# Layer-norm variances as one row per 128 tokens, spread to all partitions by four transfers

## The diff under test

The variance matmul is cut into four of 128 tokens each. Each writes 32 partitions of the first 128 columns of its bank, so quarter q of the tokens stands on partitions 32q to 32q+31. ScalarE's log and exp work on this 128x128 square, in a tile `inv` of its own. Four transfers on SyncE's queue read one row of each quarter and write it to all 128 partitions of `rstd`, 64 KB each. VectorE's scale and affine stand four parts after the variance instead of two. The banks that hold the centred values are kept for two parts more.

```diff
+SPREAD = 4
+QUARTERS = TOK // P
+REP = P // QUARTERS
...
-                    life = (var - part) % (PARTS * STEPS) + 2.5
+                    life = (var - part) % (PARTS * STEPS) + SPREAD + 0.5
...
+        inv = sb("inv", [P, P])
...
+                    for _, kind, layer, c, which in jobs_in(part, 2):
+                        if kind == "var" and exists(i, c):
+                            n = norm_no(i, layer, c, which)
+                            sp.wait_ge(rstd_done, n + 1)
+                            for q in range(QUARTERS):
+                                sp.dma_start(rstd[:, q * P:(q + 1) * P],
+                                             inv[q * REP:q * REP + 1, :].unsqueeze(1).to_broadcast([1, P, P])).then_inc(rstd_spread, 16)
...
-                    nc.tensor.matmul(dst[:], average[:], square[:], start=True, stop=True).then_inc(ready[kind], 1)
+                    for n in range(QUARTERS):
+                        last = nc.tensor.matmul(dst[n * REP:(n + 1) * REP, 0:P], average[:, 0:REP], square[:, n * P:(n + 1) * P],
+                                                start=True, stop=True)
+                    last.then_inc(ready[kind], 1)
...
-                    after(act, scaled, mine - 1)
-                    nc.scalar.activation(rstd[:], src[:], ACT.Ln, bias=eps_ln).then_inc(done[kind], 1)
+                    after(act, rstd_spread, line(mine, 16 * QUARTERS, -16 * QUARTERS))
+                    nc.scalar.activation(inv[:], src[:, 0:P], ACT.Ln, bias=eps_ln).then_inc(done[kind], 1)
...
-                nc.scalar.activation(rstd[:], rstd[:], ACT.Exp, scale=-0.5).then_inc(rstd_done, 1)
+                after(act, scaled, n)
+                nc.scalar.activation(inv[:], inv[:], ACT.Exp, scale=-0.5).then_inc(rstd_done, 1)
...
-                dve.wait_ge(rstd_done, n + 1)
+                dve.wait_ge(rstd_spread, line(n, 16 * QUARTERS, 16 * QUARTERS))
...
-                norms(i, PARTS * r, 2, scale)
+                norms(i, PARTS * r, SPREAD, scale)
                 stage(i, r, 4, rden2_of)
-                norms(i, PARTS * r + 1, 2, scale)
-                norms(i, PARTS * r, 2, affine)
-                norms(i, PARTS * r + 1, 2, affine)
+                norms(i, PARTS * r + 1, SPREAD, scale)
+                norms(i, PARTS * r, SPREAD, affine)
+                norms(i, PARTS * r + 1, SPREAD, affine)
...
-                norms(i, PARTS * r + 2, 2, scale)
-                norms(i, PARTS * r + 2, 2, affine)
+                norms(i, PARTS * r + 2, SPREAD, scale)
+                norms(i, PARTS * r + 2, SPREAD, affine)
```

More of the change, by code:

```diff
@@ L311, in build @@
         rstd_done = sem("rstd_done")
+        rstd_spread = sem("rstd_spread")
         affine_done = sem("affine_done")
```

## The computation

```python
def layernorm(x, g, b, eps=1e-05):
    mu = x.mean(-1, keepdims=True)
    var = ((x - mu) ** 2).mean(-1, keepdims=True)
    return (x - mu) / jnp.sqrt(var + eps) * g + b

def transformer_layer(bmask, query, key, values, apply_pos, p):
    k, q, v = ...                      # projections, 8 heads of 16
    att = attention(q, k, v, ...)      # two softmaxes, the first gives a distance decay
    q2 = concat(att) @ p['oW'].T + p['ob']
    x = layernorm(query + q2, p['ln1_g'], p['ln1_b'])
    if apply_pos:
        ff = jax.nn.relu(x @ p['w1'].T + p['b1']) @ p['w2'].T + p['b2']
        x = layernorm(x + ff, p['ln2_g'], p['ln2_b'])
    return x

y = transformer_layer(1, ctx, ctx, ctx, True, P(0))
x = transformer_layer(1, x, x, x, False, P(1))
x = transformer_layer(0, x, x, y, True, P(2))
```

## The kernel as it stood

| | before |
|---|---|
| median of 3 runs | 1357.26 us (1357.04 to 1359.8) |
| span of the profiled execution, beside the 1357.26 us of the timed runs | 1356.1 us |
| VectorE busy | 1233.0 us, 91% |
| TensorE matmul busy | 1159.5 us, 86% |
| ScalarE busy | 1041.3 us, 77% |
| GpSimd busy | 888.0 us, 65% |
| transfers kx from kh, 384 of 32 KB | median 1.9 us from issue to landing |

### One profiled run, no edit

One profiled execution on the slowest core, in us unless ns is written; L12 is line 12 of the kernel. 1 busy time (PEld: TensorE's weight loads), 2 busy tenths in 40 slices (PEclk: granted clock), 3 DMA queues, 4 the chain that ended last, 5 costly groups with the idle time before them and its releaser, 6 DMA issues.

```text
span 1356.1 us, 23994 instructions
## 1 busy us (share of the span) xinstructions
PE 1159.5 (86%) x6731; PEld 585.6 (43%) x6825; DVE 1233.0 (91%) x2105; ACT 1041.3 (77%) x1889; POOL 888.0 (65%) x993
## 2 busy tenths in 40 slices
PE   2678798989899888989999998988989998998866
PEld 1244344444444444444444444444444444444432
DVE  5678999999999999999999999999999999999561
ACT  2557788887888888787888878788887878887652
POOL 3647777666677766776776766776776766767260
PEclk9878999998999999999999999999999999999977
DMA  5000000100000010000000010000000000000000
GB/s 127 17 16 16 25 16 17 28 12 23 20 26 16 16 30 8 23 23 23 15 22 24 8 31 15 23 17 21 23 15 25 13 23 24 16 9 8 12 13 8
DMA packets 45153, 28.91 MB, mean 21 GB/s; under 512 B 10344, under 2 KB 38716, under 8 KB 45116
## 3 DMA queue, kind: packets, MB, share of 16 engines
q1 hardware_dynamic: 40464, 26.89, 7.5%
q10 hardware_dynamic: 4652, 1.57, 0.7%
HBM read 10.87 MB, written 4.98 MB: 12 GB/s over the span
## 4 chain that ended last, share of the span: by engine, by line
DVE 54%; issue 18%; PE 17%; ACT 5%; POOL 3%; DVEq 1%; SPq 1%; DMA 1%; POOLq 0%; ACTq 0%
DVE W L789 13%; DVE W L772 13%; DVE neg L793 7%; DVE neg L757 7%; DVE E L764 5%; DVE normed L822 3%; PE psJ L507 3%; PE psJ L516 2%; PE psO L461 2%; PE psS L435 2%; POOL tree L943 2%; PE psJ L393 2%; DVE rden L782 2%; DVE att L811 1%; PE psJ L501 1%
## 5 line engine op out<-in xcount | busy, mean ns | idle before, releaser
L951 POOL TENSOR_TENSOR W<-W,decay 128x512 f32<-128x512 f32 x192 | 243.8, 1270 | 209.0 <-DVE W L772 209.0
L943 POOL TENSOR_TENSOR tree<-E 128x256 f32<-128x256 f32 x192 | 204.3, 1064 | 123.2 <-ACT E L588 123.2
L772 DVE TENSOR_TENSOR_SCAN W<-E,keep 128x512 f32<-128x512 f32 x192 | 258.4, 1346 | 5.2 <-ACT E L588 5.2
L943 POOL TENSOR_TENSOR tree<-tree 128x128 f32<-128x128 f32 (+1 forms) x384 | 232.2, 605 | 30.1
L789 DVE SCALAR_TENSOR_TENSOR W<-W,raw 128x512 f32<-128x512 f32 x192 | 230.9, 1202 | 9.9 <-ACT W L610 9.9
L958 POOL TENSOR_TENSOR W<-W,rden 128x512 f32<-128x512 f32 x192 | 202.1, 1052 | 51.1 <-DVE rden L782 49.8
L435 PE MATMUL psS<-kx,kh 128*64 128x512 f32 x768 | 215.0, 639 | 17.4 <-DMA kx<-kh 2.9
L461 PEld LDWEIGHTS psO<-vx,PT 128*64 128x64 f32 x3072 | 161.3, 143 | 107.5 <-issue 99.5
L588 ACT ACTIVATE E<-E 128x512 f32<-128x512 f32 x192 | 120.8, 629 | 92.6 <-DVE E L764 91.6
L461 PE MATMUL psO<-vx,PT 128*64 128x34 f32 x3072 | 183.2, 232 | 5.1 <-ACT PT L616 2.5
L599 ACT ACTIVATE W<-W,small 128x512 f32<-128x512 f32 x192 | 138.1, 719 | 45.4 <-POOL W L958 43.1
(11 more groups left out here) (101 smaller groups left out, 1716.7 us busy)
## 6 DMA issues: line engine op xcount, KB each, us to landing
kx<-kh SPq DMA_DIRECT2D x384, 32.0 KB, 1.9
xin<-in_ctx SPq DMA_DIRECT2D x16, 256.0 KB, 2.9
xin<-in_x SPq DMA_DIRECT2D x16, 256.0 KB, 2.7
out<-outb SPq DMA_DIRECT2D x16, 256.0 KB, 2.3
kx<-in_L_xattn_w SPq DMA_DIRECT2D x4, 256.0 KB
skew<-hidden ACTq DMA_DIRECT2D x1, 768.0 KB
hT<-skew ACTq DMA_DIRECT2D x2, 384.0 KB, 5.4
kx<-in_L_xattn_kW SPq DMA_DIRECT2D x1, 192.0 KB
```

The source lines that it names most:

```text
L772: nc.vector.tensor_tensor_scan(W[t][:, ::-1], E[t][:, 1:H * S + 1][:, ::-1], keep[:, BMASK[layer]][:, ::-1], 0.0, ALU.add, ALU.mult).then_ ...
L943: nc.gpsimd.tensor_tensor(tree[k][:], src[:, :, 0:half], src[:, :, half:2 * half], ALU.add).then_inc(tree_step, 1)
L951: nc.gpsimd.tensor_tensor(W[t][:], W[t][:], decay[:, layer], ALU.mult).then_inc(decay_done, 1)
```

## A guess before measuring

VectorE was taken to bound the steady rounds. Exposed norms' 11 us, less about 3 us hidden by the later scale, plus 3 us for the late affine, gave +11 us: 1368 us, range 1356 to 1388 us.

## Timing with the edit

Change in run time: +36.5%.

| | before | after |
|---|---|---|
| median of 4 runs | 1358.53 us | 1854.43 us (1851.16 to 1857.89) |
| ratio | | 1.3653, 95% interval 1.3628 to 1.3678 |
| span of the profiled execution | 1356.1 us | 1851.8 us (its time: 1854.21 us) |
| VectorE busy | 1233.0 us | 1236.0 us |
| TensorE matmul busy | 1159.5 us | 1261.8 us |

The account below looks back on a forecast made before the run.

Parts of the forecast that it names:

- VectorE sets the pace in the steady rounds: Steady rounds: VectorE's slices read nine tenths or more; it waits for the inverse deviation on only 6 of 80 norms.
- cheaper log, exp and variance matmul: TensorE and ScalarE: no gain in steady rounds; where the pipeline drains, 2.52 us per norm becomes an estimated 1.2 us.
- The transfers: After the exp: last lands about 4 us later; net +2.7 us per exposed norm, some four norms, 11 us.
- the landing: End of each transfer on SyncE's queue: some 1.9 us, the page's median for another transfer there.
- the four issues: SyncE's queue, per norm: four issues take 2.5 us, since eight issues there span 4.93 us.
- the two norms on the last chain: Pipeline drain: two norms certainly exposed, each net +2.7 us.
- The late affine: Two norms per round feeding ff1: ff1 starts about 2.5 us later, costing 0 to 1 us per round, some 3 us.
- the scores' slack: Steady rounds: shifted scores end at 612.0, VectorE needs them at 612.13, so the slack is eaten but mostly holds.
- The rival: Fill and drain: shorter TensorE and ScalarE work saves 13 us, plus 5, giving 1349 us; faster by over 0.2%: chance 0.11.

## Afterwards

### Why the prediction was wrong

**What it got right.** It said slower, that VectorE sets the pace in the steady rounds, and that cheaper log, exp and variance matmul bring nothing there. With the narrow rows and no transfers the kernel took 1453.9 us, with the full-width norm at the same late place 1460.9: the narrowing brings 7 us at most, and a steady round takes 85.3 us with it and 85.0 us without. Its time was wrong by 486 us (1368 forecast, 1854 measured), for two terms.

**The transfers, the main cause.** The changed kernel spreads each quarter of a variance row from one partition to all 128 by a transfer, four per norm. The prediction said that four transfers are issued in 2.5 us, that the last lands about 4 us after the exp, and that only some four norms, where the pipeline fills or drains, are exposed. Measured, exp to scale is 10.05 us in a norm in the middle of the run, VectorE waits for the transfers at all 80 norms, and those waits are 414.6 us. Without the transfers the kernel took 1453.9 us, so the transfers cost 400 of the 496 us. The term that was mis-sized is the landing, 6.2 us in the median instead of the 1.9 that was carried over from another transfer on that queue. That one reads 16 partitions with 2 KB each; the new one reads 512 bytes of a single partition 128 times. With the source alone changed, so that each transfer of 64 KB read all 128 partitions (and the row was not spread), the landing was 1.9 us and the kernel took 1524.4 us: reading one partition 128 times costs 330 us by itself. While one-partition transfers run the trace shows 27 GB/s, and at that rate the 4 x 65,536 bytes of a norm take 9.7 us, close to the 10.05 us seen.

The Trainium skill, page "SBUF — State Buffer", section "Door 1: The DMA port swizzle", says that a DMA's bandwidth goes by how many of the 16 SBUF ports its partitions reach, and gives four neighbouring partitions, one port, about 27 GB/s. The 27 GB/s of this trace agree with it. An estimate from that page of the Trainium skill would have been 65,536 bytes / 27.2 GB/s = 2.4 us for one such transfer and 9.6 us for four one after another; a single one measured here landed in 3.9 us from its issue. That it is the port of the source partition which sets the rate is not shown: no run here reads two or four partitions.

**SyncE's queue.** The prediction priced the four issues and not their place in the order. With the wide source, the kernel was still 71 us above the one without transfers. When SyncE took the norm's transfers ahead of the eight fills of kx instead of behind them, the time fell from 1524.4 to 1483.9 us. So 41 us were the 5 us of fills in front of one norm per round: a steady round fell from 88.5 to 85.4 us. The 30 us left beside 1453.9 stand where the pipeline fills and drains, since a steady round without transfers takes 85.3 us. There the prediction's price was near: the two norms on the last chain make VectorE wait 10.73 and 15.90 us with wide transfers, 8.03 and 14.32 us before, which is 2.7 and 1.6 us more where 2.7 was forecast.

**The late affine.** The prediction said that ff1 starts 2.5 us later, that the scores' slack of 2.6 us takes this, and that it costs 0 to 1 us per round, some 3 us in all. The kernel before with nothing but the scale and affine two parts later took 1460.9 us, 103 us more; with only the two norms late that feed ff1 (the feed-forward part's first matmul) it took 1457.2. A steady round took 85.0 us instead of 77.9, so the cost is 7 us per round where 0 to 1 was allowed. So the late affine, named in the prediction, costs over thirty times its price. The step that failed is the shift of one row by 2.5 us as if nothing else moved. It looked at the scores of the step in which one norm is late, and the other norm is followed at once by a transpose of the output and three more ff1 matmuls. It left out ScalarE, which takes ff1's output in its fixed order ahead of decay and exp: its wait for ff1 rose from 34.1 to 129.7 us. And it left out TensorE's clock: in a step looked at in the kernel with all five late, TensorE waits 2.14 and 1.60 us, the granted clock is at half, and ff1's first matmul takes 2.05 us instead of 1.10; with only two late it waits 4.20 us and again takes 2.05. How much of the 100 us is the clock and how much the order, no run here separates. The traces give a hint: with the same 6731 matmuls TensorE was busy 1159.5 us before, 1201.7 with all five norms late and 1207.8 with two, so the slower clock stretched its own work by 42 to 48 us, and the rest is time in which engines wait. TensorE also took over the pace that the prediction left with VectorE: the chain that ended last ran through VectorE for 54% before, and with all five late through TensorE for 42% and VectorE for 23%.

**The rival.** The prediction's strongest way to the other side was a fill and drain made shorter by cheap norms, at 1349 us. The 7 us that the narrowing brings at the same place are the most of it that was seen; its steady rounds are no shorter, so they do come from fill and drain.

### What to carry to other kernels

Price a transfer by a row with the same source partitions, not by one of the same queue or size. A row spread from one partition moved 27 GB/s here with all DMA engines two thirds busy on the mean, and four such transfers made a latency of 10 us. When a stage is moved later behind an engine that is full, follow all that waits in order behind its first consumer on every engine, since the slack of one consumer says nothing of the others. Count too what stands ahead on a queue that takes its waits in order.

### What the runs showed of the hardware

- A transfer of 64 KB in 512-byte pieces landed in 1.9 us when it read 128 partitions and in 3.9 us when it read one partition 128 times and stood alone; as one of four in a row it took 4.4 to 9.0 us. While four ran, the DMA engines were 65% to 70% busy at 26 to 29 GB/s.
- Issues slowed with the source too: four in 3.99 us with the one-partition source, and 2.41 to 2.45 us with the wide one.
- Four variance matmuls that each write 32 partitions took 0.43 us in all, where the one over 512 columns took 1.02 us, both at the full granted clock.
- The mean granted TensorE clock was the lower, the more TensorE had to wait: 0.960 before, 0.917 with the late place, 0.873 with the wide transfers and 0.809 with the whole change. TensorE's busy time rose from 1159.5 to 1261.8 us, though it had less to do.
